# An eight-core transformer block with 160 experts: combine weights by DRAM broadcast alone, stored in two parts, with seven PSUM banks for the up products

### What does this kernel compute?

```python
h = layernorm(x) * (1 + ca) + sa
x = x + ga * attn_ref(h, ...)           # gated convolutions and small matrices
h = layernorm(x) * (1 + cb) + sb        # the "second norm"
x = x + gb * ffn_ref(h, ...)

def ffn_ref(h):                         # 256 tokens of 128 on a core
    probs = sigmoid(h @ router_w.T + expert_bias)         # 160 experts
    top_w, top_idx = top_k(probs, 8)
    top_w = top_w / (sum(top_w) + 1e-9) * 2.5
    combine = zeros(T, 160).at[arange(T), top_idx].set(top_w)
    h1 = silu(einsum('th,eih->eti', h, w_gate))           # 160 x 64 x 128
    routed = einsum('eti,ehi->th', h1 * combine.T[:, :, None], w_down)
    shared = silu(h @ w_gate_shared.T) @ w_down_shared.T
    return routed + shared
```

### What was edited?

- All twenty quads take their combine weights from DRAM. The selection matrices, the float16 copies and `c_spread` are gone. The transposed weights are stored in two parts from ScalarE's queue: the first 32 experts, then 128. The ring of broadcasts has four places.
- The up products rotate through seven banks, two of which were the target of the spreading.
- 13 weight pieces instead of 17 are loaded ahead of the broadcasts. The order of the pieces, and the places of their splits, are new. GpSimd splits none.
- The residual is added by TensorE with a scaled identity, so the second norm's statistics read PSUM. The router's low parts are made by VectorE, earlier.

```diff
-URING = 5
+URING = 7
-CRING = 3
+CRING = 4
-EARLY = [gate_piece(0), down_piece(0), gate_piece(1), gate_piece(2), gate_piece(3), down_piece(1), gate_piece(4),
-         down_piece(2), down_piece(3)]
-POOLED = EARLY[7:]
-LATER = [(3, 3, gate_piece(5)),
-         (8, 5, gate_piece(6)), (10, 7, gate_piece(7)), (12, 9, gate_piece(8)), (13, 10, down_piece(4)),
-         (14, 11, gate_piece(9)), (15, 12, down_piece(5)), (16, 13, down_piece(6)), (17, 14, down_piece(7)),
-         (18, 15, down_piece(8)), (19, 16, down_piece(9))]
+EARLY = [gate_piece(0), gate_piece(1), down_piece(0), gate_piece(2), gate_piece(3), gate_piece(4)]
+LATER = [(3, -1, gate_piece(5)), (5, 3, down_piece(1)), (8, 4, gate_piece(6)), (9, 5, down_piece(2)),
+         (11, 6, gate_piece(7)), (12, 8, down_piece(3)), (13, 9, gate_piece(8)), (14, 10, down_piece(4)),
+         (15, 11, gate_piece(9)), (16, 12, down_piece(5)), (17, 13, down_piece(6)), (18, 14, down_piece(7)),
+         (19, 15, down_piece(8)), (20, 16, down_piece(9))]
-SPREAD_AT = {6: 0, 8: 1, 11: 2, 15: 3}
+FIRST = 32
-BEFORE_C = 17
+BEFORE_C = 13
-    return quad + LAG - (4 if quad == 1 else 3)
+    return quad + LAG - (1 if quad == 1 else 2)
-    U = (MB, FB, WB, TB, VB)
+    U = (MB, FB, WB, TB, VB, CV, V1)
...
-            sp.wait_ge(s["cT_set"], 2)
-            sp.dma_start(cd, cT0[:]).then_inc(s["c_out"], 16)
...
-            for quad in range(SPREAD, QUADS):
+            for quad in range(QUADS):
+                if quad == FIRST // 8:
+                    sp.wait_ge(s["rest_out"], 16)
                 load_c(quad)
-                k = quad - SPREAD - CRING
-                if k >= 0 and k % 2 == 0 and rest + k // 2 < PIECES:
-                    load(rest + k // 2)
+                if quad >= 2 and BEFORE_C + quad - 2 < PIECES:
+                    load(BEFORE_C + quad - 2)
...
-            for i in POOLED:
-                pool.wait_ge(*loaded(i))
-                g.tensor_scalar(high(i), staged(i), ES, None, ALU.mult).then_inc(s["w_hi_pool"], 1)
...
+            def c_store(part):
+                act.wait_ge(s["cT_set"], part + 1)
+                if part == 0:
+                    act.dma_start(cd[0:FIRST, :], cT1[:]).then_inc(s["c_out"], 16)
+                else:
+                    act.dma_start(cd[FIRST:, :], cT0[:]).then_inc(s["rest_out"], 16)
...
-                        c_halves()
+                    if step == 1:
+                        c_store(i)
+                        if i == 0:
+                            c_rows(1)
                 if step == 0:
-                    c_rows()
+                    c_rows(0)
...
-            dve.wait_ge(s["base_set"], 1)
+            x2 = [(Y, VB)[t][:, 0:D] for t in range(NT)]
             for t in range(NT):
                 dve.wait_ge(s["o_ps"], t + 1)
-                e.scalar_tensor_tensor(out=res[:, t, :], in0=(Y, VB)[t][:, 0:D], scalar=0.5 / ES, in1=res[:, t, :], op0=ALU.mult,
-                                       op1=ALU.add).then_inc(s["x2_set"], 1)
-            for t in range(NT):
-                dve.wait_ge(s["x2_set"], t + 1)
-                e.bn_stats(st2[:, t, :], res[:, t, :]).then_inc(s["stats2"], 1)
+                e.bn_stats(st2[:, t, :], x2[t]).then_inc(s["stats2"], 1)
...
-            split_lo(EARLY[1])
+            for t in range(NT):
+                e.tensor_scalar(res[:, t, :], x2[t], 0.5 / ES, None, ALU.mult).then_inc(s["x2_set"], 1)
...
+            for i in EARLY[4:] + split_after(-1):
+                split_lo(i)
             for quad in range(QUADS):
...
+            for t in range(NT):
+                mm((Y, VB)[t][:, 0:D], id_big[:], res[:, t, :], start=True, stop=False)
...
-                pe.wait_ge(s["cx_set"], 2)
+                pe.wait_ge(s["ss_set"], 1)
+                pe.wait_ge(s["cw_set"], 1)
                 for t in range(NT):
-                    last = mm(CV[0:96, t * P:(t + 1) * P], cwx[:, t, 0:96], idf16[:])
+                    last = turn(V1[0:FIRST, t * P:(t + 1) * P], cw[:, t, 0:FIRST], idf[:])
...
-            def c_spread(quad):
-                if quad == 0:
-                    pe.wait_ge(s["ss_set"], 1)
-                    pe.wait_ge(s["cT_set"], 1)
-                else:
-                    pe.wait_ge(s["gm"], quad)
-                for b in range(2):
-                    for j in range(2):
-                        w, at = slice(64 * j, 64 * j + 32), (2 * quad + b) * P
-                        last = mm(spread[:, (2 * j + b) * T:(2 * j + b + 1) * T], zsel[w, at:at + P], c16[w, :])
-                last.then_inc(s["cb_ps"], 1)
```

More of the change, by code:

```diff
@@ L65 @@
                ("ha_b", 1), ("hb_b", 1), ("dwa_k", ML * DC), ("sym_k", ML * KS), ("A", ML * DS), ("BmT", ML * DS),
-               ("c", 1), ("edge", 3), ("sel", 16)):
+               ("c", 1), ("edge", 3)):
     V[_n] = (_at, _w)
@@ L137, in hi_step @@
 def hi_step(quad):
-    return quad + LAG - (4 if quad == 1 else 3)
+    return quad + LAG - (1 if quad == 1 else 2)
 def split_after(quad):
-    return EARLY_AFTER.get(quad, []) + [i for _, after, i in LATER if after == quad]
+    return [i for _, after, i in LATER if after == quad]
 def build(nc, x, halo_d, hmask, vecs, mats, wmod_d, outT_d, ones2_d, isym_d, frow_d, rsgT, idf_d, w_d, out):
-    cd = nc.dram_tensor("combine", (E - ES0, T), F32, kind="Internal").ap()
+    cd = nc.dram_tensor("combine", (E, T), F32, kind="Internal").ap()
     with ExitStack() as ctx:
@@ L193, in build @@
         inb2, nws = sb("inb2", [P, ML]), sb("nws", [P, 1])
-        ga_row, ga_abs, ga_sgn, ga = (sb(n, [P, D]) for n in ("ga_row", "ga_abs", "ga_sgn", "ga"))
+        ga = sb("ga", [P, D])
         gb_mag, gb_sgn, gb, cbc = (sb(n, [P, 1]) for n in ("gb_mag", "gb_sgn", "gb", "cbc"))
@@ L210, in build @@
         ve2, rstd2 = sb("ve2", [P, NT]), sb("rstd2", [P, NT])
[L211 to L215, removed]
+        cT0, cT1 = sb("cT0", [P, T]), sb("cT1", [FIRST, T])
         dum = sb("dum", [P, 1])
+        id_big = sb("id_big", [P, P])
         warm = sb("warm", [P, DI], F16)
@@ L237, in build @@
         zs = below[:, at:at + T].bitcast(F16).rearrange("p (k t) -> p k t", k=2)
+        ga_row, ga_abs, ga_sgn = (below[:, 3 * QCOLS + i * D:3 * QCOLS + (i + 1) * D] for i in range(3))
         g_h, g_l = sb("g_h", [P, GRING, QCOLS], F16), sb("g_l", [P, GRING, QCOLS], F16)
@@ L342, in load_c @@
             def load_c(quad):
-                k = quad - SPREAD
-                if k >= CRING:
+                if quad >= CRING:
                     sp.wait_ge(s["gm"], quad - CRING + 1)
-                of = cd[8 * k:8 * k + 8, :].rearrange("(a b) t -> a (b t)", a=2).rearrange("(o a) k -> o a k", o=1)
-                sp.dma_start(c_all[:, k % CRING], of.broadcast_to([INTER, 2, QCOLS])).then_inc(ld_c[k % CRING], 16)
+                of = cd[8 * quad:8 * quad + 8, :].rearrange("(a b) t -> a (b t)", a=2).rearrange("(o a) k -> o a k", o=1)
+                sp.dma_start(c_all[:, quad % CRING], of.broadcast_to([INTER, 2, QCOLS])).then_inc(ld_c[quad % CRING], 16)
             for k in range(2, BEFORE_C):
                 load(k)
-            sp.wait_ge(s["cT_set"], 2)
-            sp.dma_start(cd, cT0[:]).then_inc(s["c_out"], 16)
-            for k in range(BEFORE_C, BEFORE_C + BESIDE_C):
-                load(k)
             sp.wait_ge(s["c_out"], 16)
-            rest = BEFORE_C + BESIDE_C
-            for quad in range(SPREAD, QUADS):
+            for quad in range(QUADS):
+                if quad == FIRST // 8:
+                    sp.wait_ge(s["rest_out"], 16)
                 load_c(quad)
-                k = quad - SPREAD - CRING
-                if k >= 0 and k % 2 == 0 and rest + k // 2 < PIECES:
-                    load(rest + k // 2)
+                if quad >= 2 and BEFORE_C + quad - 2 < PIECES:
+                    load(BEFORE_C + quad - 2)
             for t in range(NT):
@@ L426, in _ @@
             pool.wait_ge(s["ga_out"], 1)
[L427 to L433, removed]
+            g.tensor_scalar(ga_sgn, ga_row, 0.0, 0.5, ALU.is_ge, ALU.subtract).then_inc(s["ga_set"], 1)
+            pool.wait_ge(s["ga_set"], 1)
+            g.tensor_tensor(ga_abs, ga_row, ga_sgn, ALU.mult).then_inc(s["ga_set"], 1)
+            pool.wait_ge(s["ga_set"], 2)
+            g.tensor_scalar(ga_abs, ga_abs, 4.0, 0.5, ALU.mult, ALU.max).then_inc(s["ga_set"], 1)
+            pool.wait_ge(s["ga_set"], 3)
+            g.tensor_tensor(ga[:], ga_abs, ga_sgn, ALU.mult).then_inc(s["ga_set"], 1)
             pool.wait_ge(s["z_lo"], 1)
@@ L439, in _ @@
                                 ALU.mult).then_inc(s["z_edge"], 1)
-            pool.wait_ge(s["ga_set"], 1)
+            pool.wait_ge(s["ga_set"], 4)
             pool.wait_ge(s["ld_outT"], 16)
@@ L529, in _ @@
             act.wait_ge(s["ga_ps"], 1)
-            a(ga_row[:], CV[:, 0:D], ACT.Copy).then_inc(s["ga_out"], 1)
+            a(ga_row, CV[:, 0:D], ACT.Copy).then_inc(s["ga_out"], 1)
             act.wait_ge(s["z_ps"], 1)
@@ L535, in _ @@
```

(107 more changed lines are left out.)

38 lines of the change are left out of this document (7 added, 31 removed).

### What did one profiled run look like?

The page is one execution under the profiler, slowest core; times in us unless marked ns, Lnnn a source line. Parts: engine busy times, 40 slices in busy tenths (PEclk is TensorE's granted clock), DMA queues, the critical chain, the costliest instruction groups (busy, mean ns, idle before and its releaser), DMA issues.

```text
span 95.0 us, 1840 instructions; the slowest of 8 cores (92.6 to 95.0 us)
## 1 busy us (share of the span) xinstructions
PE 86.2 (91%) x661; PEld 70.5 (74%) x661; DVE 75.7 (80%) x140; ACT 64.0 (67%) x118; POOL 22.6 (24%) x52
## 2 busy tenths in 40 slices
PE   5997999997779899999999999999999999989380
PEld 3695767885558677778888888988888888858160
DVE  4667999906979999999498899969789999895531
ACT  2369485579999699999839679696986853120500
POOL 5375948984879100000000000000000000000000
PEclk9999999999999999999999999999999999999999
DMA  2689999999999999913967999999957576640001
GB/s 50 146 229 282 334 317 322 328 300 290 300 288 319 302 319 297 376 38 91 274 285 110 355 278 326 278 231 312 352 211 211 150 207 140 240 160 5 0 0 55
DMA packets 7402, 21.62 MB, mean 228 GB/s; under 512 B 1049, under 2 KB 2146, under 8 KB 7394
## 3 DMA queue, kind: packets, MB, share of 16 engines
q1 hardware_dynamic: 7234, 21.38, 74.6%
q10 hardware_dynamic: 160, 0.14, 0.4%
HBM read 21.25 MB, written 0.26 MB: 227 GB/s over the span
## 4 chain that ended last, share of the span: by engine, by line
DMA 65%; DVE 17%; issue 6%; SPq 6%; PE 2%; ACT 1%; DVEq 0%
DMA c_all<-combine 28%; DMA wg<-w_dram 24%; DVE s_all L817 9%; DMA wd<-w_dram 7%; DMA combine<-cT 6%; DVE g_l L825 5%; DVE wd_l L634 2%; ACT g_h L602 1%; SPq L326 1%; SPq L325 1%; SPq L324 1%; SPq L320 0%; SPq L322 0%; SPq L329 0%; SPq L323 0%
## 5 line engine op out<-in xcount | busy, mean ns | idle before, releaser
L586 ACT ACTIVATE s_all<-bank 128x512 f32<-128x512 f32 x40 | 22.8, 608 | 6.9 <-PE bank L865 6.2
L817 DVE TENSOR_TENSOR s_all<-s_all,c_all 128x1024 f32<-128x1024 f32 x16 | 19.6, 1222 | 5.6 <-DMA c_all<-combine 5.5
L863 PE MATMUL bank<-x_h,wg 128*128 128x256 f16 x80 | 21.8, 273 | 0.0
L864 PE MATMUL bank<-x_h,wg 128*128 128x256 f16 x80 | 21.8, 273 | 0.0
L865 PE MATMUL bank<-x_l,wg 128*128 128x256 f16 x80 | 21.8, 273 | 0.0
L1071 PE MATMUL bank<-s_all,wd 128*128 128x256 f32 x80 | 18.9, 379 | 0.0
L602 ACT ACTIVATE g_h<-s_all 128x1024 f16<-128x1024 f32 x10 | 10.5, 1055 | 8.8 <-DVE s_all L817 8.8
L1071 PEld LDWEIGHTS bank<-s_all,wd 128*128 128x128 f32 x80 | 14.5, 190 | 1.7
L825 DVE SCALAR_TENSOR_TENSOR g_l<-s_all,g_h 128x1024 f16<-128x1024 f32 x10 | 12.2, 1219 | 1.2 <-ACT g_h L602 1.1
L863 PE MATMUL bank<-g_h,wd_h 128*128 128x256 f16 (+1 forms) x40 | 10.5, 267 | 2.2 <-DVE g_l L825 2.2
L634 DVE SCALAR_TENSOR_TENSOR wg<-wg 128x1024 f16<-128x1024 f32 x9 | 11.0, 1218 | 0.0
(11 more groups left out here) (266 smaller groups left out, 136.4 us busy)
## 6 DMA issues: line engine op xcount, KB each, us to landing
c_all<-combine SPq DMA_DIRECT2D x16, 512.0 KB, 6.2
wg<-w_dram SPq DMA_DIRECT2D x10, 512.0 KB, 7.1
wd<-w_dram SPq DMA_DIRECT2D x10, 512.0 KB, 6.8
s_all<-mats_dram SPq DMA_DIRECT2D x1, 513.0 KB, 5.8
s_all<-mats_dram SPq DMA_DIRECT2D x2, 256.0 KB, 6.2
rsd<-rsgT_dram SPq DMA_DIRECT2D x1, 288.0 KB, 8.1
s_all<-wmod_dram SPq DMA_DIRECT2D x1, 256.0 KB, 6.0
c_all<-outT_dram SPq DMA_DIRECT2D x1, 192.0 KB, 5.9
```

Of the source, the lines that this page charges most:

```text
L586: a(s_slot(quad, duo % 2 * 2 * T, 2 * T), U[duo % URING][:], ACT.Silu, scale=1.0 / ES).then_inc(s["s_done"], 1)
L817: e.tensor_tensor(s_slot(quad), s_slot(quad), c_all[:, k % CRING], ALU.mult).then_inc(s["gm"], 1)
L863: mm(dst, lh, rh, start=start, stop=False)
L864: mm(dst, ll, rh, start=False, stop=False)
```

### What were the times without the change?

| what | us |
|---|---|
| time, median of 2 runs (95.3 to 95.68) | 95.49 |
| the profiled execution's own time | 96.75 |
| its span on the slowest core, core 1 (the others 92.6 to 93.4) | 95.0 |
| TensorE busy, of the span | 86.2 |
| VectorE busy | 75.7 |
| ScalarE busy | 64.0 |
| GpSimd busy | 22.6 |

### Faster or slower?

New time over old: 1.102, so slower.

| what | us |
|---|---|
| time after, median of 11 runs (105.51 to 109.56) | 107.31 |
| time before, median of 10 runs (95.3 to 97.09) | 96.16 |
| ratio after / before, 95% interval | 1.102 (1.094 to 1.110) |
| the profiled execution's own time, and its span on core 7 | 108.47, 106.4 |
| TensorE, VectorE, ScalarE busy | 90.8, 76.4, 64.3 |

The kernel is 10.2% slower. Ratios in this document compare only the fast executions of each kernel, without those in which a die fell behind at a lower clock or the time was over 1.5% above the fastest, so they differ from the quotients of the medians (here 1.116). VectorE and ScalarE do nearly the same work as before (76.4 us for 75.7, 64.3 for 64.0), and the times between grew.

A forecast was written before the change was run, and what follows sets the result against it. The prediction took the DMA stream's last weight load to bound the kernel: its end stays within 1 us of 86.5, and the shorter head and deeper ring take about 1 us off, giving 94.6 us, range 92.2 to 97.2.

The forecast's parts named there:

- the sum by the last load: DMA behind the store: 27 loads, 14.2 MB at 284 to 289 GB/s from 37 us, last landing at 86 to 87.
- 5 us of later waits: VectorE in the loop: loses about 3 us waiting for the first product, but has some 5 us of later waits to shed.
- The ring of four: Broadcast buffers: four places let transfers fill the DMA's hole after 70 us.
- The first product was put near 42 us: Loop start: the store's 32 KB first part done near 37 us, VectorE's first product near 42 us.
- the lag of eight quads: TensorE in the expert loop: its lag of eight quads hides most of the first product's latency.
- The gains: Spreading matmuls removed and the 0.47 us residual pass off the router's chain: together about 3.5 us of TensorE time, if weights arrive.
- the shorter head and the deeper ring: Whole span: together they take about 1 us off, with the DMA end within 1 us of 86.5.
- The 3 us of spreading matmuls: TensorE's queue: four sets of about 0.39 us removed, with gaps after and before each, some 3 us.
- The way to the slower side: Broadcasts slow: loads a tenth slower than 284 GB/s, last landing near 91 us, 99 us; slower by over 2% given 0.25.

The follow-up runs named there:

- both reliefs: Changed kernel with the first four broadcasts left out (products take a resident tile) and the seven late weight pieces after every second quad: 98.73 us, ratio 1.011.
- The new head alone: Kernel before with the spin cut from 12 to 8, the bias matmul ahead of it and ScalarE's loads in the new order: 99.12 us, ratio 1.035.

### Why was the prediction wrong?

The prediction was 94.6 us, within 2% of before. Measured were 107.31 against 96.16 us, a ratio of 1.102 (1.094 to 1.110).

**The main cause** is the demand on the DMA between 38 and 66 us, on which VectorE and then TensorE wait. VectorE multiplies the activations of each quad (eight experts) by its combine weights, the product below, and for that needs the quad's broadcast. The change adds four 512 KB broadcasts and puts a weight piece of 512 KB behind each of seven broadcasts. With the four broadcasts left out (their products multiply by a tile that is there already) the kernel took 100.97 us, with 97.49 for the kernel before beside it; with the seven pieces after every second broadcast, all bytes kept, 102.44 (97.49), a ratio of 1.057 (1.050 to 1.064); with both, 98.73 (96.64), a ratio of 1.011 (1.004 to 1.019). Nine of ten points go with these two. With 17 weight pieces loaded ahead of the broadcasts, so that three instead of seven stand between them, it took 106.64 (96.64): the same demand, met earlier. From the computing of the combine weights to its end a core took 60.8 us in the kernel before (mean of eight, one profiled execution), 69.9 in the changed one, and 61.8 with both.

**The step that failed** is the sum by the last load: it took the 27 loads behind the store as one stream that ends at 86 to 87 us, let the core's end follow the last of them, and had VectorE lose about 3 us at its first product and shed 5 us of later waits. The rate was right: 278 to 320 GB/s in the stretches from 42 to 70 us of core 4, a core at full clock. But the stream does not run by itself. A broadcast into the ring of four goes out only when the product four before it is done, so a late product makes a later load late. Each broadcast with a piece behind it is 1.05 MB, about 3.6 us at 290 GB/s, and VectorE finished a quad of the first eight every 2.8 us before ((54.03 - 34.67) / 7). On core 4 its waits for broadcasts went from 4.1 to 8.9 us, none of them shed. The 5 us to be shed were those of the slowest core before (5.5 us); the other seven had only 0.6 to 4.1. The eighth product starts at 59.62 instead of 54.03 us. From 66 us VectorE has no wait for the DMA and in the stretches from 70 and 80 us it is busy for 9.04 and 10.0 of 10 us, so the lateness stays: the last product starts 4.9 us late, the core ends 4.9 us late. The last broadcast of core 4 went out at 82.88 us, just after the sixteenth product ended at 82.85 (KB, us to landing):

```profile
c_all<-combine SPq DMA_DIRECT2D x1, 512.0 KB, 4.1
```

It landed at 87.0 us, near where the prediction had the last load, and the product that uses it began only at 89.72. So on this core the landing came out nearly as forecast, and the time did not follow from it. On the other cores the last one landed at 88.1 to 94.8 us.

**The ring of four** was expected to fill the DMA's hole after 70 us. It did not: there VectorE is the limit, and the DMA share is 0.67, then 0.43. A ring of three in the changed kernel was not run.

**The first product was put near 42 us, hidden by the lag of eight quads.** It came at 38.15 us on a core at full clock and at 43.76 on the slowest. That its latency does not matter held: with the four broadcasts moved but not waited for, the time was 107.54 us, and 6.7 us of wait appeared at once at the fifth product. On core 4 only 1.04 us before the first product is a wait for the broadcast; the rest is VectorE's work on the low parts of weight pieces.

**The gains.** The shorter norm and the rest of the head made the weights ready at 30.18 instead of 32.04 us on core 4, 1.9 us earlier, where about 1 us had been put down to the shorter head and the deeper ring together. The first product did not gain by it. With both reliefs it waits for nothing and still starts 6.9 us after the weights are computed, against 2.6 us in the kernel before, because the changed order puts low parts ahead of it. The 3 us of spreading matmuls left TensorE's queue, but TensorE had only 6.75, 7.86 and 7.67 busy us in stretches of 8, 10 and 10, so they were not on the path.

**The clock was not in the prediction at all.** In the profile before, the granted clock is 1.00 on every core in every stretch. In the changed kernel it falls towards the lower level, 1.2 for 2.4 GHz, in two places. In the loop it follows TensorE's waits for VectorE: with 17 pieces ahead of the broadcasts TensorE was busy for 3.87 of 8 us and the stretch's clock was 0.79, and in the two runs with both reliefs no profiled core lost it from 16 to 80 us. The Trainium skill, "TensorE: Matmul & The Clock Gate", section "HAM oscillation — how this bites in real kernels", describes this pattern, a wait for a transfer after which the work goes on at half the clock. The traces agree, with that 0.79. It is not what every wait does: core 0 of the changed kernel waited 11.7 us for broadcasts, 2.2 at most at once, and kept 0.997.

In the head some cores run at the lower level around 8 to 16 us: core 5 of the changed kernel at 0.66 and core 7 at 0.64, then 0.51. Core 7 has its weights at 35.50 us where core 4 has them at 30.18, and this makes 5.3 of the 8.4 us between the two spans. The new head alone, in the kernel before, cost 3.5% (2.8 to 4.2%), and all of it before the weights: from there to the end its cores took 60.7 us on the mean, against 60.8.

**The way to the slower side** that was named had the loads a tenth slower, the last landing near 91 us, and 99 us. The loads were not slower (278 to 320 GB/s); the reader needed them sooner than they came.

**What stays open.** With both reliefs the loop still takes 1.0 us longer than before on the mean (61.8 for 60.8 us); the rest of the change (seven banks, the residual in PSUM, the order of the low and high parts) was not taken apart, and VectorE's 5.3 us of waits for high parts, 1.1 to 4.0 before, are only a likely part of it. The slowest cores of its profiled execution (99.76 us) are slow by their head: weights at 34.48 and 35.55 us and spans of 96.1 and 97.2, where the core with 30.43 spans 92.1. What makes a head late is open. Putting the spin and the bias matmul back left no late core in the one profile of the changed kernel so built, but its time did not fall (ratio 1.114, 1.103 to 1.124), as its loop took 71.3 us; in the relieved kernel it changed nothing that the times show (1.019 against 1.011, intervals that overlap), and one core was still late. ScalarE's order of loads was not put back there, so how much goes to the late matrix and how much to the shorter spin was not tried apart.

### What carries over to other kernels?

Check a DMA budget against the order of need, not only at the last landing: write down when each consumer wants its transfer and what stands ahead of it in the queue. Where the ring makes a load wait for its reader, a late reader also makes the next loads late. Time lost before a stretch in which another engine is full was not won back here, and the deeper ring did not help in that stretch. A wait on TensorE's path can cost twice, once as the wait and once as the lower clock after it, and where the slowest of all cores counts, some core collects both. A span divided at one step that every core passes shows which part a change moved.

### What did the runs show of the hardware?

- A small store from a queue of its own is not free of the others' traffic: 32 KB from ScalarE's queue landed in 3.2 us in the changed kernel, where the last weight load had been issued 4.5 us earlier, and in 5.4 us with 17 pieces ahead, where four of 512 KB were issued between 30 and 36 us around the store at 32.4. The Trainium skill, "DMA: Bandwidth & Descriptors", section "Issuing engines are not separate DMA queues", says that DMAs of all issuing engines run on the same 16 DMA engines and interleave; these two figures agree.
- A crowded queue shows in the time to landing and not in the rate: from 36 to 66 us on core 4 the broadcasts' median landing went from 6.9 to 10.3 us, while the mean rate rose from 249 to 313 GB/s.
- The same eight spinning matmuls took 1.05 us on seven cores of the kernel before with the new head, and 1.89 us on the one whose clock had fallen to 0.50 (8 to 12 us). A first matrix 1.77 us late did not bring the fall on one core, one 1.66 us late came with it on another.
- The granted clock in the profile's rows can miss a low clock at the start: with four broadcasts left out and the pieces after every second one, core 4 shows 1.00 in every stretch, but its eight spinning matmuls took 1.89 us and its weights were ready at 34.48 us. In the kernel before, the first twelve took 2.74 us on every core and twelve that start at 6.4 to 7.5 us took 1.47, at 1.00 in both.
